# A change to the start of the first batch: halves of the queries' weights, another engine for three splits, later loads of late weights

**Profiler page.** The page is one execution under the profiler, slowest core; times in us unless marked ns, Lnnn a source line. Parts: engine busy times, 40 slices in busy tenths (PEclk is TensorE's granted clock), DMA queues, the critical chain, the costliest instruction groups (busy, mean ns, idle before and its releaser), DMA issues. The chain is left out here.

```text
span 698.5 us, 17927 instructions
## 1 busy us (share of the span) xinstructions
PE 683.0 (98%) x5977; PEld 632.9 (91%) x5978; DVE 466.6 (67%) x960; ACT 438.9 (63%) x1208; POOL 275.2 (39%) x431
## 2 busy tenths in 40 slices
PE   7899999999999999999999999999999999999997
PEld 7789989999899898998989978898879999999997
DVE  5778778887877877888887675365645675333333
ACT  4688887887878888788788875242334654232232
POOL 5843324243243342333556541057230453424233
PEclk9999999999999999999999999999999999999999
DMA  8353554545454454454546433003575997677660
GB/s 294 122 157 106 149 146 125 137 133 148 118 154 135 119 150 136 128 140 136 146 127 172 113 78 129 0 1 116 164 241 175 351 331 260 251 248 268 225 258 8
DMA packets 59001, 111.67 MB, mean 160 GB/s; under 512 B 13900, under 2 KB 34638, under 8 KB 56272
## 3 DMA queue, kind: packets, MB, share of 16 engines
q1 hardware_dynamic: 47072, 89.99, 41.2%
q0 software_dynamic: 8864, 18.38, 9.2%
q10 hardware_dynamic: 3024, 2.76, 1.3%
HBM read 63.74 MB, written 16.67 MB: 115 GB/s over the span
## 5 line engine op out<-in xcount | busy, mean ns | idle before, releaser
L955 PE MATMUL PS<-BIG 128*128 128x256 f32 (+1 forms) x1164 | 196.7, 323 | 1.7 <-DVE BIG L782 1.1
L955 PEld LDWEIGHTS PS<-BIG 128*128 128x128 f32 x1164 | 166.8, 191 | 16.1 <-DVE BIG L782 1.3
L629 ACT ACTIVATE PR<-PS,NMX 128x256 f32<-128x256 f32 x256 | 117.7, 475 | 4.1 <-DVE NMX L788 4.1
L1944 PE MATMUL PS<-XST,W 128*128 128x128 f32 x1012 | 116.7, 275 | 0.0
L1944 PEld LDWEIGHTS PS<-XST,W 128*128 128x128 f32 x1012 | 114.9, 192 | 0.1
L638 ACT ACTIVATE PR<-PR,RINV 128x256 f32<-128x256 f32 x256 | 105.9, 518 | 0.0
L482 POOL DMA_DIRECT2D PT<-PR x128 | 64.9, 513 | 50.3 <-DVE PR L800 42.6
L800 DVE STREAM_TRANSPOSE PR<-PR 128x512 f32<-128x512 f32 x124 | 80.5, 685 | 2.5 <-ACT PR L638 1.7
L788 DVE TENSOR_REDUCE NMX<-PS 128x4 f32<-128x1024 f32 x64 | 75.5, 1199 | 1.3 <-PE PS L1013 1.3
L975 PE MATMUL PS<-KVF,WQ 128*128 128x128 f32 x512 | 65.5, 281 | 1.7 <-DMA WQ<-in_wq_t 1.4
L1451 POOL DMA_INDIRECT out_x<-YS,WHO x23 | 31.9, 1386 | 88.5 <-DVE YS L1811 61.0
(11 more groups left out here) (186 smaller groups left out, 1178.0 us busy)
## 6 DMA issues: line engine op xcount, KB each, us to landing
W<-in_w SPq DMA_DIRECT2D x21, 1408.0 KB
PT<-PR SPq DMA_DIRECT2D x368, 64.0 KB, 2.3
PT<-PR POOLq DMA_DIRECT2D x128, 64.0 KB, 2.5
W<-in_w SPq DMA_DIRECT2D x8, 640.0 KB
turned<-CXN SPq DMA_DIRECT2D x15, 256.0 KB, 2.0
INT<-turned POOLq DMA_DIRECT2D x56, 64.0 KB, 2.7
xs_sorted<-C SPq DMA_DIRECT2D x26, 128.5 KB, 3.2
W<-in_w SPq DMA_DIRECT2D x8, 352.0 KB
```

The costliest lines, as they stand in the source:

```text
L629: last = act.activation(probs, logits, ACT.Exp, bias=NMX[:, g, own, p % 2:p % 2 + 1], accum_out=SUM[:, p, own:own + 1])
L955: last = pe.matmul(dst, stat(s, k), mov(m, k), start=n == 0, stop=n == len(todo) - 1)
L1944: last = pe.matmul(h[:, P * c:P * (c + 1)], lhs13(W13[par], k, c), XST[par][:, k, :], start=k == 0, stop=k == KD - 1)
```

**Starting point.**

- time, median of 3 (lowest to highest): 699.16 us (697.88 to 699.66)
- profiled execution: its own time, its span: 700.27 us, 698.5 us
- mean granted TensorE clock: 0.998
- TensorE matmuls busy: 683.0 us (98%)
- TensorE weight loads busy: 632.9 us (91%)
- VectorE, ScalarE, GpSimd busy: 466.6, 438.9, 275.2 us
- GB/s moved in the first two fortieths of the span: 294, 122

**Reference program.**

```python
def cross(x, latents, shift, scale, ...):          # x: context, latents: rows of x
    x = layer_norm(x, ln1_w, ln1_b)
    lat = layer_norm(latents, ln2_w, ln2_b) * (1.0 + scale[:, None, :]) + shift[:, None, :]
    q = lat @ Wq.T
    k, v = split(concatenate((x, lat), axis=-2) @ Wkv.T)     # 16 heads of 64
    w = softmax((q * s) @ (k * s).T)                          # s = 1 / sqrt(sqrt(64))
    return (w @ v) @ Wo.T

x = x + cross(ctx, layernorm(x), cond, cond, ...)
x = x + ffn(layernorm(x), ...)       # shared part, and one of 8 experts for each row
```

**Modification.** The queries' weights come in two loads, one for each half of the heads. VectorE alone splits the keys' weights of the first half and the first batch's inputs; GpSimd begins with the second half's keys, then waits until batch 1's inputs are turned before it splits the values. VectorE does the first half's remainders of queries and keys ahead of the normalisation of batch 1, except for its statistics. ScalarE rounds the first queries before the second half's keys, and issues the two small loads `LNP` and `COND`. The loads of the shared weights and of the router are issued behind batch 1's input loads and batch 2's rows.

```diff
@@ SyncE
+                    load_late()                      # in batch(0, first=True), behind load_inputs(sp, 1)
...
-            sp.dma_start(LNP[:, :, :], a["ln"]).then_inc(d_small, 16)
-            sp.dma_start(COND[:, :, :], a["cond"]).then_inc(d_small, 16)
...
             load_keys(0)
-            sp.dma_start(WQ[:, :, :], a["wq_t"].rearrange("(k p) e -> p k e", p=128)).then_inc(d_wq, 16)
+            load_queries(0)
+            load_queries(1)
             load_keys(1)
             load_rows(1)
...
+            def load_late():
+                load_w2(sp, STAGE[:, 1, 0:FT * D].rearrange("p (k d) -> p k d", k=FT), a["ws2"], a["ws2_last"], d_w2,
+                        stacked=True)
+                sp.dma_start(mem["RT"][:, :, :], a["router"].rearrange("(k p) e -> p k e", p=128)).then_inc(d_rt, 16)
+                load_w13(0)
@@ GpSimd
             norms(0)
-            pool.wait_ge(v_xn1, 1)
-            keys_lo(pool, 0, 1, p_wk_lo)
-            pool.wait_ge(a_ctx0, 1)
-            pool.tensor_tensor(KVL[0][:, :, 0:P], KVF[0][:, :, 0:P], KVH[0][:, :, 0:P].bitcast(FP32),
-                               ALU.subtract).then_inc(p_ctx0, 1)
-            pool.wait_ge(a_kvh, 1)
-            pool.tensor_tensor(KVL[0][:, :, P:KEYS], KVF[0][:, :, P:KEYS], KVH[0][:, :, P:KEYS].bitcast(FP32),
-                               ALU.subtract).then_inc(p_kvl, 1)
-            norms(1)
             for k in (1, 0):
                 keys_lo(pool, 1, k, p_wk_lo)
-            for k in (1, 0):
-                for i in range(2):
+            norms(1)
+            pool.wait_ge(v_cxn, 1)
+            for i in range(2):
+                for k in (1, 0):
                     values_lo(pool, k, i, p_wv_lo)
             batch(0, 0, first=True, between=wo_split)
@@ ScalarE
+            act.dma_start(LNP[:, :, :], a["ln"]).then_inc(d_small, 16)
+            act.dma_start(COND[:, :, :], a["cond"]).then_inc(d_small, 16)
             keys_hi(0)
...
+            q_hi(0, 0)
             keys_hi(1)
-            q_hi(0, 0)
@@ VectorE
-            keys_lo(dve, 0, 0, v_wk_lo)
+            for k in (1, 0):
+                keys_lo(dve, 0, k, v_wk_lo)
+            dve.wait_ge(a_ctx0, 1)
+            dve.wait_ge(a_kvh, 1)
+            dve.tensor_tensor(KVL[0][:, :, :], KVF[0][:, :, :], KVH[0][:, :, :].bitcast(FP32),
+                              ALU.subtract).then_inc(v_kvl0, 1)
+            q_lo(0, 0)
             norm_stats(1)
-            q_lo(0, 0)
+            k_lo(0, 0, 0)
+            k_lo(0, 0, 1)
             norm_rows(1)
-            k_lo(0, 0, 0)
             transpose_inputs(1)
-            k_lo(0, 0, 1)
             batch(0, 0, first=True)
@@ TensorE
-            pe.wait_ge(d_wq, 16)                     # now d_wq[h], in q_unit
             q_unit(0, 0, 0, 0)
-            pe.wait_ge(v_wk_lo, 1)
-            pe.wait_ge(p_wk_lo, 1)
-            pe.wait_ge(p_ctx0, 1)
+            pe.wait_ge(v_wk_lo, KD)
...
-                    if first and H == 0:
-                        pe.wait_ge(p_wv_lo, 4)
+                    if early(h, 2):
+                        pe.wait_ge(p_wv_lo, KD * (h + 1))
```

More of the change, by code:

```diff
@@ L224, in attention_part @@
         d_rr = sem("d_rr")
-        d_wq = sem("d_wq")
+        d_wq = [sem(f"d_wq{i}") for i in range(2)]
         d_wk = [sem(f"d_wk{i}") for i in range(2)]
@@ L261, in attention_part @@
         a_ctx0 = sem("a_ctx0")
-        p_ctx0 = sem("p_ctx0")
+        v_kvl0 = sem("v_kvl0")
         t_warm = sem("t_warm")
@@ L397, in load_keys, with load_queries @@
                 sp.dma_start(RAWK.rearrange("p (k e) -> p k e", k=KD)[:, :, part], wkv[:, :, part]).then_inc(d_wk[H], 16)
+            def load_queries(H):
+                part = slice(INNER // 2 * H, INNER // 2 * (H + 1))
+                sp.dma_start(WQ[:, :, part], a["wq_t"].rearrange("(k p) e -> p k e", p=128)[:, :, part])\
+                  .then_inc(d_wq[H], 16)
             load_keys(0)
-            sp.dma_start(WQ[:, :, :], a["wq_t"].rearrange("(k p) e -> p k e", p=128)).then_inc(d_wq, 16)
+            load_queries(0)
+            load_queries(1)
             load_keys(1)
@@ L405, in _ @@
                          a["wo_t"].rearrange("(k p) d -> p k d", p=128)).then_inc(d_wo, 16)
-            load_w2(sp, STAGE[:, 1, 0:FT * D].rearrange("p (k d) -> p k d", k=FT), a["ws2"], a["ws2_last"], d_w2,
-                    stacked=True)
-            sp.dma_start(mem["RT"][:, :, :], a["router"].rearrange("(k p) e -> p k e", p=128)).then_inc(d_rt, 16)
             def load_w13(k):
                 sp.dma_start(STAGE[:, k, 0:2 * F], a["ws13"][:, k, :]).then_inc(d_w13[k], 16)
-            load_w13(0)
+            def load_late():
[3 more added lines that the diff above has]
+                load_w13(0)
             batch(0, first=True)
@@ L620, in exps @@
                 elif p == 0:
-                    act.wait_ge(p_wk_lo, 3)
+                    act.wait_ge(p_wk_lo, KD)
                     act.wait_ge(p_wv_lo, 4 * H)
-                    act.wait_ge(v_wk_lo, 1)
+                    act.wait_ge(v_wk_lo, KD)
                 for own in range(2):
@@ L754, in modulate @@
                 wait_inputs(dve, n)
-                if not isinstance(n, int) or n > 1:
-                    dve.wait_ge(p_kvl, n - 1)
+                if not isinstance(n, int) or n > 2:
+                    dve.wait_ge(p_kvl, n - 2)
                 keys = KVF[par][:, :, :].rearrange("p k (t i q) -> p k t i q", t=2, i=4)
@@ L964, in q_unit @@
                     pe.wait_ge(v_kvf, b + 1)
+                if early(h, 2):
+                    pe.wait_ge(d_wq[h], 16)
                 if not early(h, 1):
@@ L980, in k_unit @@
                 if isinstance(h, int) and h == 1:
-                    pe.wait_ge(p_wk_lo, 3)
+                    pe.wait_ge(p_wk_lo, 2)
                 if H == 0 and i == 0:
                     pe.wait_ge(a_kvh, b + 1)
-                    pe.wait_ge(p_kvl, b + 1)
+                    if isinstance(b, int) and b == 0:
+                        pe.wait_ge(v_kvl0, 1)
+                    else:
+                        pe.wait_ge(p_kvl, b)
                 if not early(h, 2):
```

**Effect.** About level: a run takes 0.3% less time than it did.

The changed kernel took 696.08 us (median of 7; 695.90 to 698.13), the kernel before beside it 698.46 us. The ratio is 0.997, with a 95% interval of 0.9961 to 0.9980: 2.4 us by the medians, 2.1 us by the ratio.

The account below looks back on a forecast made before the run. TensorE, busy for 98% of the span, was taken to set the end. Of first logits 3 us earlier, part given back on GpSimd, 2.0 to 3.0 us, say 2.4, passes on: 696.8 us, range 695.1 to 698.5.

Parts of the forecast that it names:

- The time: Whole kernel: 2.0 to 3.0 us, say 2.4, passes on and is kept by TensorE without slack: 696.8 us.
- The first queries 1.4 us earlier: First query matmuls: with half the weights landed early, start near 8.5 us instead of 9.95, 1.4 us earlier.
- The first logits 3 us earlier: First logits on TensorE: both key remainders now come first on VectorE, so they start near 15.7 us, 3 us earlier.
- The clock, up to half a microsecond: TensorE's lowered clock, 0.86 in the stretch after the first logits, may partly go, worth up to half a microsecond.
- The part given back on GpSimd: GpSimd's queue: batch 1's input split at 29.3 us instead of 31.22, its key matmuls 30.6 instead of 32.59, 2.0 us earlier.
- GpSimd's wait until VectorE has normalised: GpSimd's values' splits, at 16.62 us before, wait until batch 1's inputs are turned, near 17.3 us, giving part back.
- The late loads: Slower case: 1.4 MB issued behind batch 1's loads holds up the first probabilities' transfers by 4 us: 701 us; slower at 0.08.

**Why the prediction was right, and where its reason was not.**

The main cause of the 2.4 us is VectorE's order. It forms both remainders of the first keys before it normalises batch 1's rows, so TensorE's first logits start at 15.52 us instead of 18.76. With VectorE's old order put back alone, the changed kernel took 1.0014 of the time before the change (0.9970 with the new order): all of the gain and more was lost. In its two executions with a mean granted clock of 1.000 that kernel took 697.99 and 698.14 us, where the kernel before at 0.999 or more took 698.16, so the order is worth about 2 us without any help of the clock. It is not sufficient: put alone into the kernel before, the new order measured 0.9993, within the scatter. Two other parts keep its lead alive. GpSimd waits while VectorE normalises (without that wait, 0.9987), and the late weights no longer stand in the queue ahead of batch 1's inputs (with them back, 1.0001, though the first logits still started at 15.57 us: the lead was lost behind them). Undone singly, these three cost 3.1, 1.2 and 2.2 us by the ratios, each known to about a microsecond, and together far more than the 2.1 us that the change brings by its ratio, so they are not independent. Not undone singly, so of unknown share, are the move of the splits from GpSimd to VectorE, ScalarE's new order and the two small loads on its queue.

Point by point:

- The time: 696.8 us forecast, 696.08 measured. The 0.7 us between them are the base: the forecast started from 699.16 us, the kernel before measured beside the changed one took 698.46. A saving of 2.4 us was to pass to the end because TensorE has no slack. The trace shows 2.54 us at the first probabilities times values (39.09 instead of 41.63 us) and 2.53 at the last (414.85 instead of 417.38). Right.
- The first queries 1.4 us earlier: 1.10 measured. VectorE started 0.3 us later than before, at 3.68 instead of 3.39 us. That half of the weights would land well before its use was too generous: variants with the same loads waited up to 1.04 us for it, though the changed kernel's own trace shows no such wait.
- The first logits 3 us earlier: 3.24 measured. Right, and for the reason given.
- The clock, up to half a microsecond: the logits take 1.70 us instead of 2.39, and the granted clock of the 12 us behind them is 1.00 instead of 0.86. But filling the gap of the kernel before with idle matmuls, which kept the clock up as well, gave 0.9997: in the trace, what the clock gave back there was lost again in a wait of 0.86 us for ScalarE. Executions of the kernel before that kept a mean clock of 0.999 or more had a median of 698.16 us, 0.3 less than the 698.46 beside the changed kernel, so the clock's share is put at about 0.3 us, within what was forecast.
- The part given back on GpSimd: batch 1's input split was forecast for 29.3 us and its key matmuls for 30.6; they came at 29.16 and 30.52. The times are right, the meaning is the step that failed. The prediction took these matmuls' 2.0 us for what limits the lead. When GpSimd did that split 1.55 us sooner, the key matmuls started 1.53 us earlier, but the values behind them only 0.12 us earlier: the wait is slack. What reduces 3.24 to 2.54 us lies on VectorE. Its row maxima of the second half are 3.0 us earlier (28.72 instead of 31.72), the values only 2.52; in between stand batch 2's statistics, whose last aggregate began 0.45 us behind the one before it, where the kernel before needed 0.09. Why it did is not shown.
- GpSimd's wait until VectorE has normalised was counted as a cost only, through its later queue. Its gain, 1.2 us by the run without it, was missing from the sum.
- The late loads were counted as a risk only, of holding up the first probabilities. That did not happen: TensorE waited 0.22 us there. Their gain was missing: in their old place they delay the fetch of batch 1's inputs from 19.41 to 23.80 us, and TensorE stands idle for 3.10 us.

So the sum came out right with two of its supports uncounted and one limit put on the wrong engine; that they balance was luck.

**What to carry to other kernels.**

When an engine's queue holds work for now and work for later, it is the whole queue up to the next thing needed that counts: taking the urgent items first pays only if what then follows is not slowed or starved by something else. So look for the engine beside which its instructions take longer, and for the transfers ahead in the queue, before moving an item. A wait that a trace shows on the busiest engine can be slack all the same: follow it to the next common point before counting it. And removing such a wait can gather idle time into one long gap, behind which TensorE ran slower here in most executions. Where the granted clock differs from one execution to the next, compare executions at the same clock before giving a loss to the schedule.

**What the runs showed of the hardware.**

VectorE beside GpSimd: normalising a 128x256 tile took 0.41 us with GpSimd waiting and 1.39 us in the run that did not hold it, while each GpSimd split took 1.25 to 1.28 us either way. Even a copy of 128x2 elements, at 19.93 us in the changed kernel, took 1.12 us beside a split, where others took 0.15. This is new time that the change itself costs: modulating batch 1's inputs took 2.46 us (24.52 to 26.98) beside GpSimd's output-weight splits, 1.08 before. The Trainium skill ("SBUF — State Buffer", section "Who interferes with whom") says that the two engines share a pair of ports, that a scalar operation or copy in a two-port mode can need it, and that whichever starts first holds it for its whole instruction. These rows agree: a VectorE instruction that met a split took up to 0.98 us longer, less than the 1.25 us of one split.

TensorE's clock fell behind gaps of 2.08, 2.08 and 2.09 us ahead of the second values (which then took 4.53 to 4.58 us instead of 3.0), and behind the 2.11 us ahead of the first logits of the kernel before (2.39 us instead of 1.70). But in the run with VectorE's old order back a gap of 2.08 us at the same place was followed by 3.00 us. Ahead of batch 1's queries the same holds: 2.13 us with the new order alone were followed by 2.98 us of queries instead of 2.05, but 3.10 us with the late loads in their old place by 2.05. The gap's length alone does not tell, and one kernel differs between its executions: the mean granted clock of the kernel before was 0.998 or less in 41 of 73, and 0.999 or more in 32.

One matmul of the float32 identity stands as two records: 14 of them gave 28 and took 3.29 us. Two of the runs were mis-sized by reading the count of the records as one of matmuls.
